# A two-layer decoder kernel: the value projection of the cross attention at other places in TensorE's order, and a last stage with one order per engine

## The chip, the cores and the metric

The kernel runs on all 8 NeuronCores of one Trainium2 chip. Each core computes 2 of the 16 batch rows, and every core runs the same program on its own data. A core has five engines that run on their own and meet by semaphores only: TensorE (PE, matmuls), VectorE (DVE), ScalarE (ACT), GpSimd (POOL) and SyncE (SP, which here only issues DMAs). The metric is the device time of one execution in microseconds (us), of the slowest core. One execution was also taken with the profiler, on every core; the profile page shows the slowest one, core 3.

## What is computed

Cut to what matters, with layernorm written `ln`:

```python
x = x + L0_attn(ln(x), ...)          # Toeplitz mixing over the 16 batch rows: silu(u) * conv(silu(v)), then Wo
x = x + L0_xattn(ln(x), ctx, ...)    # 16 heads of 8, 256 queries on 1601 context rows, q and k layernormed per head
x = x + L0_ffn(ln(x), ...)           # gate, up, down with blockwise FP4 quantise and dequantise of x, h and weights
x = x + L1_attn(ln(x), ...)          # linear recurrence over 256 tokens between two projections
x = x + L1_xattn(ctx, ctx, ln(x))    # causal softmax attention, 16 heads of 8, 256 queries
x = x + L1_ffn(ln(x), ...)           # three projections folded into one, tanh
```

x is (16, 256, 128) and ctx (16, 1601, 128), all in float32. A core holds its two batch rows transposed in `xT`, 128 features by 512 tokens; below they are called batch 0 and batch 1.

## The kernel before

The program is three stages, one after the other, each a block that all engines leave together.

**Stage one** (`stage_first`) does the Toeplitz mixing for the core's tokens. It needs the projection v of all 16 batch rows: 16 steps of two 256-column products (`project`, L307), each followed by a scaling on VectorE (L483), a Silu on ScalarE per two steps (L424) and 32 small products per two steps (`convolve`, L322). Ahead of this loop TensorE and ScalarE prepare the keys of batch 0 for the cross attention in four chunks (`keys.project`, `keys.variance`, L131 and L147; squares and roots on ScalarE), and TensorE then projects the values of batch 0 (`keys.values`, L193: chunks 0 to 3, 13 products of 128 columns), which ScalarE copies out of PSUM (`take_values`, L201). After the loop come a fold of two weights (L378, L381), three products that only keep TensorE busy (`keep_warm`, L313), the output projection (L385) and the addition to `xT` (L513).

**Stage two** (`stage_cross`) is the cross attention, and beside it batch 0's feed-forward and recurrence. It runs in steps. A group is four heads of one batch row, 8 groups in all. For each group the row maxima over the context are taken first: 16 PAIR items (L915, two 401-column products, then one VectorE reduction, L1114), spread over 13 steps. Three steps after a group's last pair its 13 SCORES items begin (L928, four products and one exponential on ScalarE, L1073), each followed two steps later by VALUES (L943). `order(step)` lists what TensorE does in a step: a pair, values, scores, a second pair where the step has one, then side work. `side_work()` and `BESIDE` put the side work to steps: keys and values of batch 1, the stacking of queries (STACK), the shift by the maxima (SHIFT, which waits for a chain over VectorE and GpSimd), the denominators (DEN), the output projection of a batch row (OUT), and the items of batch 0's layer 1. While there are no scores yet (up to step 16), `keep_warm` puts 3 to 6 bf16 products of 256 columns behind each pair (L901). PAIR and SCORES take two PSUM banks each, small items one; the least recently used bank is taken, so the order also decides who waits for whose bank.

**Stage three** (`stage_late`) is what is left: for batch 1 the feed-forward, the recurrence, the causal attention and the last feed-forward; for batch 0 the causal attention and the last feed-forward. It is a list of items, `late_order()`, and TensorE, ScalarE, VectorE and GpSimd all walk that one list, each doing its part of every item. Batch 1's chain is serial: XTOK (transposition), XNORM and XAPPLY (layernorm), XQUANT 0 to 9 (quantising, VectorE alone), XQT (transposition, L1441), GATE and UP (two products each, L1445; ScalarE exponentials and copies; VectorE products L1660), SIGMOID, HQUANT 0 to 9 (VectorE alone, L556 to L573), HQT (L1450), DOWN (L1454), MEAN and VARIANCE (L1458, L1461), RIN, a scan and ROUT (L1464, L1467), again MEAN and VARIANCE, QNATC (L1479), QSTACKA and QSTACKB (8 transpositions each, L1398). Between these stand the items of batch 0's causal attention: for each quarter q of its heads CMAX (q, j), j from 0 to 3, two at a time on TensorE (masks L1406, scores L1416), with one maximum each on VectorE (L1711); CSHIFT, which waits for a four-step split on GpSimd behind the last maximum; CEXP (two at a time, exponentials L1608); CVALUE; CDEN. After QSTACKB follows batch 1's own causal attention with the same items, and COUT, MEAN, VARIANCE and FINAL of both. Single-bank items take turns on a ring of five PSUM banks, in TensorE's order. `WAITS` puts products that only keep TensorE busy (L1792) ahead of some items.

Batch 0's own QSTACKA and QSTACKB stand in stage two, at its last side step but one.

## Time and profile before

| | |
|---|---|
| time, median of 3 runs | 360.75 us (359.94 to 362.34) |
| time of the profiled execution | 363.03 us |
| its span on the slowest core (core 3) | 361.5 us |
| spans of the 8 cores | 355.5 to 361.5 us |
| TensorE busy, core 3 | 301.0 us (83%) |
| VectorE busy | 223.2 us (62%) |
| ScalarE busy | 217.2 us (60%) |
| GpSimd busy | 79.6 us (22%) |
| mean granted TensorE clock, core 3 | 0.952 |

How to read it: times count from the start of the span. Stage one ends at 70 us, stage two begins with TensorE at 71.5 us, stage three at 277.0 us. "Busy" includes the products that only keep TensorE busy. Granted clock is the share of TensorE's full 2.4 GHz that it was given; 0.50 is the lower level, 1.2 GHz. Rows of the timeline print the start, the duration, the engine, the line, the operation with its operands and the count of instructions merged into the row; a float32 product counts twice. In brackets stands the idle time of that engine ahead of the row, and who ended it.

### The profile page before, as it was taken

The page shows a single profiled execution, that of the slowest core. Times are in us where ns is not written, and L with a number is a line of the kernel's source. Part 1 is how long each engine was busy: PE and PEld are TensorE (multiplying, and loading weights), DVE is VectorE, ACT ScalarE, POOL GpSimd, SP SyncE. Part 2 cuts the span into 40 slices and gives each one's busy share as a digit, 9 for nine tenths or more (in the row PEclk, how much of TensorE's full clock was granted, in tenths as well). Part 3 has the DMA queues.
Part 4 walks back from the last instruction along what each step waited for, and adds up shares of the span by engine and source line. Part 5 has one row for each costly group of instructions (what it writes and reads, how often), then busy time and mean ns, then how long its engine had stood idle before and what let it go on. Part 6 is the DMA issues. An engine that isn't in the chain of part 4 may idle for free. (4 is left out here: it accounts for less than half of the span.)

```text
span 361.5 us, 8953 instructions; the slowest of 8 cores (355.5 to 361.5 us)
## 1 busy us (share of the span) xinstructions
PE 301.0 (83%) x3026; PEld 140.9 (39%) x3026; DVE 223.2 (62%) x453; ACT 217.2 (60%) x358; POOL 79.6 (22%) x150
## 2 busy tenths in 40 slices
PE   7486988669988899988999899889998768788774
PEld 2224766424732233323334233324335324354342
DVE  0361875368788768787876987896216693327331
ACT  1058444256347776878785777878883462563744
POOL 5018315416400003000003052242001120113000
PEclk9759999899999999999999999999999985899997
DMA  6998222220122220000000000000000000000000
GB/s 149 278 324 276 67 78 107 105 102 10 40 86 105 106 105 21 2 3 2 0 2 3 2 2 2 2 3 2 1 2 2 1 2 1 0 2 4 2 1 29
DMA packets 6668, 18.32 MB, mean 51 GB/s; under 512 B 912, under 2 KB 2912, under 8 KB 6624
## 3 DMA queue, kind: packets, MB, share of 16 engines
q1 hardware_dynamic: 6128, 17.59, 14.7%
q8 instruction: 26, 0.43, 0.5%
q10 hardware_dynamic: 496, 0.16, 0.2%
q14 instruction: 18, 0.15, 0.1%
HBM read 15.84 MB, written 1.90 MB: 49 GB/s over the span
## 5 line engine op out<-in xcount | busy, mean ns | idle before, releaser
L1114 DVE TENSOR_REDUCE mpart<-banks 128x2 f32<-128x802 f32 x128 | 123.8, 991 | 27.1 <-PE banks L915 25.8
L1073 ACT ACTIVATE pT<-banks 128x1024 f32<-128x1024 f32 (+1 forms) x104 | 105.9, 1024 | 36.4 <-PE banks L928 35.1
L943 PE MATMUL acc<-pT,v 128*9 128x256 f32 (+1 forms) x832 | 64.4, 381 | 0.0
L915 PE MATMUL banks<-Kst,Qu 64*128 64x401 f16 x256 | 43.2, 336 | 9.4 <-ACT pT L1073 5.7
L928 PE MATMUL banks<-Qs,Kst 64*128 64x256 bf16 (+1 forms) x416 | 41.0, 274 | 3.3 <-DVE mpart L1114 2.4
L928 PEld LDWEIGHTS banks<-Qs,Kst 64*128 64x128 f16 (+1 forms) x416 | 12.9, 95 | 48.7 <-issue 48.7
L915 PEld LDWEIGHTS banks<-Kst,Qu 64*128 64x128 bf16 x256 | 14.1, 93 | 32.6 <-issue 29.1
L1711 DVE TENSOR_REDUCE c_nmax<-lring 128x2 f32<-128x256 f32 (+1 forms) x32 | 15.8, 549 | 7.9 <-PE lring L1416 7.7
L1167 POOL TENSOR_TENSOR accS<-accS,rinv 128x256 f32<-128x256 f32 x8 | 5.8, 726 | 67.6 <-ACT rinv L1057 67.6
L943 PEld LDWEIGHTS acc<-pT,v 128*9 128x9 f32 (+1 forms) x832 | 12.3, 88 | 21.4 <-issue 20.8
L483 DVE SCALAR_TENSOR_TENSOR vs<-pv,tscale,bvb 128x256 f32<-128x256 f32 x32 | 13.8, 475 | 9.0 <-PE pv L307 9.0
L424 ACT ACTIVATE vs<-vs 128x1024 f32<-128x1024 f32 x8 | 8.5, 1057 | 15.5 <-DVE vs L483 15.5
L1608 ACT ACTIVATE Kst<-lring 128x256 f32<-128x256 f32 (+1 forms) x32 | 13.8, 487 | 6.2 <-PE lring L1416 6.0
L307 PE MATMUL pv<-wvc,xcols 128*128 128x256 f32 x64 | 16.4, 391 | 0.5 <-DVE vs L483 0.5
L447 DVE BATCH_NORM_STATS2 st<-xnat 128x6 f32<-128x128 f32 x36 | 7.1, 276 | 13.3 <-DMA xnat<-in_x_rows_dram 13.3
L167 POOL TENSOR_TENSOR kn<-kU,krs 128x512 f32<-128x512 f32 (+1 forms) x8 | 8.3, 1032 | 31.6 <-ACT krs L157 30.2
L1406 PE MATMUL lring<-l_masks,identb 128*128 128x256 bf16 x64 | 13.1, 288 | 1.6 <-DVE c_nmax L1711 0.9
L1146 POOL TENSOR_TENSOR Qn<-emax,ezero 128x8 bf16<-128x8 f32 x8 | 1.8, 230 | 56.2 <-DVE emax L1119 56.2
L1671 DVE TENSOR_TENSOR l_y<-l_y,l_nrs 128x256 f32<-128x256 f32 x6 | 2.6, 431 | 16.9 <-ACT l_nrs L1584 16.9
L307 PEld LDWEIGHTS pv<-wvc,xcols 128*128 128x128 f32 x64 | 11.2, 189 | 3.2 <-issue 1.8
L901 PE MATMUL acc<-identb 128*128 128x256 bf16 x77 | 11.9, 275 | 0.0
L1600 ACT COPY Qs<-lring 128x512 bf16<-128x512 bf16 x8 | 4.7, 584 | 10.9 <-PE lring L1398 10.9
(326 smaller groups left out, 474.0 us busy)
## 6 DMA issues: line engine op xcount, KB each, us to landing
Kst<-kscr SPq DMA_DIRECT2D x32, 200.1 KB
xnat<-in_x_rows_dram SPq DMA_DIRECT2D x4, 512.0 KB, 13.1
xcols<-in_x_cols_dram SPq DMA_DIRECT2D x4, 512.0 KB, 14.2
ctxT<-in_ctx_cols_dram SPq DMA_DIRECT2D x2, 800.5 KB, 10.7
kscr<-khl SPq DMA_DIRECT2D x4, 400.2 KB
wt<-in_weights_dram SPq DMA_DIRECT2D x1, 576.0 KB, 15.6
cm<-in_const_mats_dram SPq DMA_DIRECT2D x1, 512.0 KB, 14.3
wp<-in_wp_dram SPq DMA_DIRECT2D x2, 256.0 KB, 10.3
```

Of the source, the lines that this page charges most:

```text
L307: ins = nc.tensor.matmul(pv[:, m % 2, k, :], xcols[:, 2 * m + k, :], wvc[:, :], start=True, stop=True)
L424: nc.scalar.activation(vs[:, n % VSB, :, :], vs[:, n % VSB, :, :], ACT.Silu).then_inc(v_in, 1)
L483: ins = v.scalar_tensor_tensor(out=vs[:, m // 2 % VSB, t % 4, :], in0=pv[:, m % 2, k, :], scalar=scale[:, t:t + 1], in1=bvb[:, :], op0=ALU ...
L901: mm(out, g.identb[:, :], g.identb[:, :].unsqueeze(1).broadcast_to([P, 2, P]), start=True, stop=True, skip_group_check=True)
L915: ins = mm(out[:, o, 0:UCOL], Qu[b][64 * o:64 * o + 64, 2 * q + i, P * half:P * half + P], keys.Kst[b][64 * o:64 * o + 64, 2 * q + i, 400 ...
L928: ins = mm(out[0:r, o, L * i:L * i + L], keys.Kst[b][64 * o:64 * o + 64, 2 * q + i, P * kt:P * kt + r], Qs[b][64 * o:64 * o + 64, 2 * q + ...
L943: ins = mm(acc[32 * i:32 * i + HD + 1, 0:L], keys.v9[b][0:r, kt, 4 * q + i, :], pT[s % PBUF][0:r, i % 2, L * (i // 2):L * (i // 2) + L], s ...
L1073: activation(pT[s % PBUF][0:r, :, :], two_banks("SCORES", s)[0:r, :, :], ACT.Exp).then_inc(exp_done, 1)
L1114: v.tensor_reduce(mpart[gr % 2][:, half, 2 * i:2 * i + 2, c], two_banks("PAIR", n)[:, :, 0:UCOL], AX.X, ALU.max)\
L1406: mm(part, identb, self.masks[:, mask, :].unsqueeze(1).broadcast_to([P, 2, P]), start=True, stop=False, skip_group_check=True)
L1608: activation(dst, src[:, 0:w], ACT.Exp).then_inc(self.exped, 1)
L1711: v.tensor_reduce(dst, src[:, 0:w].rearrange("p (i k) -> p i k", i=2), AX.X, ALU.max, negate=True).then_inc(self.maxed, 1)
```

## The change

It has three parts. In stage one the values of batch 0 are no longer projected ahead of the loop: chunk 0 goes behind the fold's first product at the end, chunk 1 behind the output projection, chunks 2 and 3 into the first side work of stage two. Two groups of four wide products that only keep TensorE busy stand around the last `keys.variance`; the three `keep_warm` products at the end go. The roots of the layernorm statistics move on ScalarE from behind the keys to chunk 1 of them. The table load for exponentials moves behind the folds' copies, and the Toeplitz matrix is built in two operations for eight.

In stage two both pairs of a step with two come first; one product less is put behind each pair of the opening steps, and six each ahead of QNAT and the first STACK; OUT of the last group comes two steps earlier and its last multiplication by the reciprocal is VectorE's, not GpSimd's; batch 0's QSTACKA and QSTACKB go to stage three.

In stage three each engine has its own list: batch 1's chain is the same on all, and a table gives, for TensorE, ScalarE (and GpSimd) and VectorE apart, behind which item of the chain each piece of batch 0's causal attention stands. Three items of batch 0's end move within batch 1's causal attention.

```diff
@@ stage_first, TensorE
                         pe.wait_ge(keys.ksq_in, n + 1)
                         keys.project(pe, n + 1, pk[:, 0, :])
+                    if n == 3:
+                        warm(WARM_LAST)
                     need(pe, keys.krs_ln, n)
                     keys.variance(pe, n, pk[:, 1, :])
...
-                pe.wait_ge(keys.krs_ln, 4)
-                for n in range(4):
-                    need(pe, keys.v9_in, n - 1)
-                    keys.values(pe, n, pk[:, n % 2, :])
+                warm(WARM_LAST)
...
-                pe.wait_ge(keys.v9_in, 4)
+                pe.wait_ge(keys.krs_ln, 4)
                 nc.tensor.matmul(pk[:, 0, 0:P], wt[:, F2, :], wt[:, F3, :], start=True, stop=True).then_inc(prod, 1)
+                keys.values(pe, 0, pk[:, 1, :])
                 convolve(NV - 1)
                 pe.wait_ge(fold, 1)
-                nc.tensor.matmul(pk[:, 1, 0:P], wt[:, F1, :], w23[:, :], start=True, stop=True).then_inc(prod, 1)
-                keep_warm(3)
+                nc.tensor.matmul(pk[:, 0, 0:P], wt[:, F1, :], w23[:, :], start=True, stop=True).then_inc(prod, 1)
...
                 ins.then_inc(out_mm, 1)
+                pe.wait_ge(keys.v9_in, 1)
+                keys.values(pe, 1, pk[:, 1, :])
@@ stage_first, ScalarE: the block from wait_ge(small, 3) to the exponential of sd moves into the key loop at n == 1
-                for n in range(4):
-                    keys.take_values(act, nc.scalar.copy, n, pk[:, n % 2, :])
...
-                act.preload_act_table_set(LN_EXP)
                 act.wait_ge(prod, 4)
                 nc.scalar.copy(w23[:, :], pk[:, 0, 0:P]).then_inc(fold, 1)
+                keys.take_values(act, nc.scalar.copy, 0, pk[:, 1, :])
                 act.wait_ge(prod, 5)
-                nc.scalar.copy(g.w123[:, :], pk[:, 1, 0:P]).then_inc(prod_in, 1)
+                nc.scalar.copy(g.w123[:, :], pk[:, 0, 0:P]).then_inc(prod_in, 1)
+                act.preload_act_table_set(LN_EXP)
+                keys.take_values(act, nc.scalar.copy, 1, pk[:, 1, :])
@@ side_work
-    for kind, n in (("CENTRE", 0), ("QMM", 0), ("QVAR", 0), ("KEY", 4), ("QNAT", 0), ("VAR", 4), ("STACK", 0), ("KEY", 5)):
+    for kind, n in (("CENTRE", 0), ("QMM", 0), ("QVAR", 0), ("KEY", 4), ("VAL", 2), ("QNAT", 0), ("VAR", 4), ("VAL", 3), ("STACK", 0),
+                    ("KEY", 5)):
...
-            add(after_scores(gr, 5), "OUT", gr // 4)
+            add(after_scores(gr, 5 if gr < GROUPS - 1 else 3), "OUT", gr // 4)
@@ BESIDE
-          + at_steps(query_items(0), [TAIL + 12, TAIL + 14, TAIL + 16, TAIL + 18, TAIL + 18]))
+          + at_steps(query_items(0)[0:3], [TAIL + 12, TAIL + 14, TAIL + 16]))
@@ stage_cross, order(step)
-            return pairs[0:1] + values + scores + pairs[1:] + side.get(step, [])
+            return pairs + values + scores + side.get(step, [])
@@ stage_cross, TensorE
-                                keep_warm(acc[:, L:2 * L], (3 if step in side else 5) + (step >= 9))
+                                keep_warm(acc[:, L:2 * L], (2 if step in side else 4) + (step >= 9))
...
-                            if (kind, n) in (("DEN", GROUPS - 1), ("QSTACKA", 0)):
+                            if (kind, n) in (("QNAT", 0), ("STACK", 0)):
+                                keep_warm(acc[:, L:2 * L], 6)
+                            if (kind, n) in (("DEN", GROUPS - 1), ("QNATC", 0)):
                                 keep_warm(bank(kind, n)[:, 0:L], 5)
@@ stage_cross, VectorE (GpSimd's part is now for n < GROUPS - 1)
+                    elif kind == "DEN" and n == GROUPS - 1:
+                        dve.wait_ge(rinv_in, n + 1)
+                        v.tensor_tensor(accS[:, n % 4, :], accS[:, n % 4, :], rinv[:, :], ALU.mult).then_inc(out_norm, 1)
@@ late_order
-def late_order():
+PLACES = {TENSOR: [3, 3, 18, 18, 7, 15, 15, 21, 30, 23, 29, 31, 23, 35, 37, 31, 33, 37, 38, 36, 39, 39, 40, 41, 42, 43, 44, 45],
...
+def late_order(engine):
...
+    chain = token_items(1)[0:1] + query_items(0)[3:] + [("CVAL", 1)] + token_items(1)[1:] + gate_items(1) + hidden_items(1)
+    chain += down_items(1) + recurrence_items(1) + query_items(1)
+    beside, out = {}, []
+    for piece, place in zip(PIECES, PLACES[engine]):
+        beside.setdefault(place, []).extend(piece_items(*piece))
+    for i, x in enumerate(chain):
+        out += [x] + beside.get(i, [])
+    causal, norm = causal_items(1), norm_items(0, FINISH)
+    a, b, c = (8, 13, 22)
+    out += causal[0:a] + [("COUT", 0)] + causal[a:b] + norm[0:1] + causal[b:c] + norm[1:] + causal[c:]
```

How it moves instructions is seen at three places. The first is TensorE in stage one, from the last chunks of the keys to the loop; `ksq` are the squares of the keys, `ctxT` the context, `pv<-wvc,xcols` the loop. Before:

```order
L131 MATMUL pk<-ctxT,wkh 128x65
L147 MATMUL pk<-ksq,cm 128x512
L147 MATMUL pk<-ksq,cm 128x65
L193 MATMUL pk<-wt,ctxT 128x128 x12
L193 MATMUL pk<-wt,ctxT 65x128
L307 MATMUL pv<-wvc,xcols 128x256 x10
```

And now:

```order
L131 MATMUL pk<-ctxT,wkh 128x65
L147 MATMUL pk<-ksq,cm 128x512
L289 MATMUL pv<-identb 128x512 x4
L147 MATMUL pk<-ksq,cm 128x65
L289 MATMUL pv<-identb 128x512 x4
L308 MATMUL pv<-wvc,xcols 128x256 x10
```

The 13 value products between the keys and the loop are gone, and eight bf16 products stand at the two places where TensorE waits for the keys.

The second is TensorE in stage three, from XQT (`l_ytok`) over GATE and UP (`l_wgu`) to the scores that follow; `l_masks` with `Kst,Qu` are CMAX. Before:

```order
L1441 MATMUL lring<-cm,l_ytok 128x128 x2
L1792 MATMUL lwarm<-identb 128x512 x4
L1445 MATMUL lring<-l_wgu,l_xqT 128x352 x4
L1406 MATMUL lring<-l_masks,identb 128x2x128 x2
L1416 MATMUL lring<-Kst,Qu 128x256 x4
L1406 MATMUL lring<-l_masks,identb 128x256 x2
L1416 MATMUL lring<-Kst,Qu 128x128 x4
```

And now:

```order
L1453 MATMUL lring<-cm,l_ytok 128x128 x2
L1804 MATMUL lwarm<-identb 128x512 x4
L1457 MATMUL lring<-l_wgu,l_xqT 128x352 x2
L1418 MATMUL lring<-l_masks,identb 128x256 x2
L1428 MATMUL lring<-Kst,Qu 128x128 x4
L1418 MATMUL lring<-l_masks,identb 128x2x128 x2
L1428 MATMUL lring<-Kst,Qu 128x256 x4
L1457 MATMUL lring<-l_wgu,l_xqT 128x352 x2
```

Four CMAX items now stand between the two GATE and the two UP products.

The third is VectorE in stage three, from the UP products (`q_t<-lring,q_t`) through SIGMOID (`l_h<-q_t,l_h`) into HQUANT; `c_nmax` are the maxima of CMAX. Before:

```order
L1660 TENSOR_TENSOR q_t<-lring,q_t 128x352 x2
L1711 TENSOR_REDUCE c_nmax<-lring 128x2 x4
L1664 TENSOR_TENSOR l_h<-q_t,l_h 128x352 x2
L1711 TENSOR_REDUCE c_nmax<-lring 128x2 x2
L556 TENSOR_REDUCE q_top<-l_h 128x22 x2
L558 TENSOR_SCALAR q_scale<-q_top 128x22 x2
L560 RECIPROCAL q_inv<-q_scale 128x22 x2
L562 TENSOR_SCALAR q_inv<-q_inv 128x22 x2
L564 TENSOR_TENSOR q_t<-l_h,q_inv 128x352 x2
```

And now:

```order
L1723 TENSOR_REDUCE c_nmax<-lring 128x2 x4
L1672 TENSOR_TENSOR q_t<-lring,q_t 128x352 x2
L1676 TENSOR_TENSOR l_h<-q_t,l_h 128x352 x2
L551 TENSOR_REDUCE q_top<-l_h 128x22 x2
L553 TENSOR_SCALAR q_scale<-q_top 128x22 x2
L555 RECIPROCAL q_inv<-q_scale 128x22 x2
L1723 TENSOR_REDUCE c_nmax<-lring 128x2 x2
L557 TENSOR_SCALAR q_inv<-q_inv 128x22 x2
L559 TENSOR_TENSOR q_t<-l_h,q_inv 128x352 x2
L561 TENSOR_SCALAR q_e<-q_t 128x352 x2
L563 TENSOR_SCALAR q_e<-q_e 128x352 x2
L1723 TENSOR_REDUCE c_nmax<-lring 128x2 x2
```

Four maxima come ahead of the UP products for two between XQT and them, none stand on either side of SIGMOID, and four stand inside HQUANT.

## Rows read from the trace of the kernel before

**Rows 1.** Timeline of TensorE, stage one, around the value products.

```profile
30.28 0.41 PE L147 MATMUL pk<-ksq,cm 128*128 128x65 f32 x2 [1.03 <-ACT krs L154]
31.35 2.02 PE L193 MATMUL pk<-wt,ctxT 128*128 128x128 f32 x16 [0.66 <-ACT krs L154]
...
35.87 1.89 PE L307 MATMUL pv<-wvc,xcols 128*128 128x256 f32 x8
```

**Rows 2.** Timeline of TensorE, end of stage one.

```profile
65.13 2.58 PE L313 MATMUL pv<-wvc,xcols 128*128 128x256 f32 x6
67.55 1.88 PE L385 MATMUL pu<-xnat,wt 128*128 128x512 f32 x4
```

**Rows 3.** Stretches of TensorE: bounds, length, busy (count), granted clock, DMA share, GB/s.

```profile
66.00:67.00 1.00, 1.00 (x4) 0.50 0.25 102
297.00:300.00 3.00, 2.73 (x13) 0.50 0.00 0
...
310.00:325.00 15.00, 12.03 (x108) 1.00 0.01 1
```

**Rows 4.** Waits of TensorE, 104 to 256 us: total, times, longest.

```profile
PE banks L915 <- ACT pT L1073: 5.7, 18, 0.7
...
PE banks L953 <- POOL Qn L1152: 1.3, 6, 0.2
```

**Rows 5.** Timeline of TensorE, stage three.

```profile
285.52 0.41 PE L1441 MATMUL lring<-cm,l_ytok 128*128 128x128 f32 x2 [0.16 <-DVE l_ytok L573]
...
300.39 1.51 PE L1450 MATMUL lring<-cm,l_h 128*128 128x128 f32 x6 [0.24 <-DVE l_h L573]
...
302.59 2.93 PE L1454 MATMUL lring<-l_hqT,l_wd 128*128 128x256 f32 x6
...
312.13 0.59 PE L1464 MATMUL lring<-l_y,wt 128*128 128x256 f32 x2
...
325.01 0.29 PE L1416 MATMUL lring<-Kst,Qu 64*128 64x128 bf16 x4 [0.20 <-ACT Qu L1593]
...
336.37 0.29 PE L1416 MATMUL lring<-Qs,Kst 64*128 64x128 bf16 x4 [0.60 <-ACT Qs L1600]
```

**Rows 6.** Timeline of ScalarE, stage one, the roots and the table load.

```profile
31.35 0.31 ACT L413 ACTIVATE tln<-var,eps 128x36 f32<-128x36 f32 x1
...
32.56 1.28 ACT L419 ACT_TABLE_LOAD   x1
```

**Rows 7.** Timeline of TensorE, products behind the pairs of stage two.

```profile
88.52 0.50 PE L901 MATMUL acc<-identb 128*128 128x256 bf16 x3
...
93.53 0.61 PE L901 MATMUL acc<-identb 128*128 128x256 bf16 x4
```

**Rows 8.** Timeline of TensorE, start of stage two.

```profile
76.40 0.68 PE L974 MATMUL banks<-bmat,l_nrs 128*128 128x128 f32 x4 [1.67 <-DVE l_nrs L1091]
```

**Rows 9.** Timeline of VectorE, maxima of the opening pairs.

```profile
88.70 4.61 DVE L1114 TENSOR_REDUCE mpart<-banks 128x2 f32<-128x802 f32 x5 [0.39 <-PE banks L915]
```

**Rows 10.** Timeline of TensorE, end of stage two.

```profile
273.20 1.05 PE L1398 MATMUL banks<-identb,Qn 128*128 128x128 bf16 x16 [0.20 <-DVE Qn L1705]
274.10 1.95 PE L994 MATMUL banks<-accS,wp 128*128 128x256 f32 x8
277.04 0.41 PE L1437 MATMUL lring<-cm,xT 128*128 128x128 f32 x2 [1.00 <-PEq L876]
```

**Rows 11.** Timeline of GpSimd, the last multiplication by the reciprocal.

```profile
273.64 0.72 POOL L1167 TENSOR_TENSOR accS<-accS,rinv 128x256 f32<-128x256 f32 x1 [16.52 <-ACT rinv L1057]
```

**Rows 12.** Timeline of VectorE, end of stage two and stage three.

```profile
276.15 0.42 DVE L1105 TENSOR_TENSOR xT<-banks,xT 128x256 f32<-128x256 f32 x1 [1.09 <-PE banks L994]
...
288.77 1.12 DVE L1660 TENSOR_TENSOR q_t<-lring,q_t 128x352 f32<-128x352 f32 x2 [2.55 <-PE lring L1445]
289.90 1.95 DVE L1711 TENSOR_REDUCE c_nmax<-lring 128x2 f32<-128x512 f32 x4
...
292.65 1.27 DVE L1711 TENSOR_REDUCE c_nmax<-lring 128x2 f32<-128x512 f32 x2
```

More of the change, by code:

```diff
@@ L308, in project @@
                     ins.then_inc(v_mm, 1)
-                def keep_warm(products):
-                    for k in range(products):
-                        nc.tensor.matmul(pv[:, 0, k % 2, :], xcols[:, k, :], wvc[:, :], start=True, stop=True)
                 def convolve(n):
@@ L1164, in _ @@
                             other_parts(pool, nc.gpsimd, n)
-                        elif kind == "DEN":
+                        elif kind == "DEN" and n < GROUPS - 1:
                             pool.wait_ge(rinv_in, n + 1)
@@ L1217, in quantise_down @@
             quantizer.dve(dve, k, [self.w[:, first:first + FF // 2], self.w[:, first + FF // 2:WIDE]], self.quantised)
-def late_order():
-    tops = lambda q: [("CMAX", (0, q, j)) for j in range(4)]
-    exps = lambda q: [[("CSHIFT", (0, q))]] + [[("CEXP", (0, q, j)), ("CEXP", (0, q, j + 1))] for j in (0, 2)]
-    one = lambda items: [[x] for x in items]
-    flat = lambda lists: [x for items in lists for x in items]
-    tokens, hidden, gates, down = token_items(1), hidden_items(1), gate_items(1), down_items(1)
-    causal = causal_items(1)
-    out = tokens[0:1] + [("CVAL", 1)] + tops(0) + tokens[1:3]
-    out += flat(woven(one(tokens[3:]), exps(0))) + tops(1)[0:2]
-    out += gates[0:5] + tops(1)[2:] + tops(2)[0:2] + gates[5:] + tops(2)[2:] + [("CVALUE", (0, 0))]
-    out += flat(woven(one(hidden[0:8]), exps(1) + exps(2))) + hidden[8:]
-    centre, variance, r_in, r_out = recurrence_items(1)
-    out += down[0:3] + tops(3)[0:2] + down[3:] + [centre] + tops(3)[2:] + [variance, ("CVALUE", (0, 1)), ("CDEN", (0, 0))]
-    out += exps(3)[0] + [r_in] + exps(3)[1] + [r_out] + exps(3)[2]
-    centre, variance, natural, *stacks = query_items(1)
-    out += [centre, ("CVALUE", (0, 2)), variance, ("CDEN", (0, 1)), natural, ("CVALUE", (0, 3)), ("CDEN", (0, 2))]
-    out += stacks + [("CDEN", (0, 3))]
-    out += causal[0:8] + [("COUT", 0)] + causal[8:17] + norm_items(0, FINISH)[0:1] + causal[17:24] + norm_items(0, FINISH)[1:] + causal[24:]
@@ new lines, with piece_items @@
+TENSOR, SCALAR, VECTOR = range(3)
+PLACES = {TENSOR: [3, 3, 18, 18, 7, 15, 15, 21, 30, 23, 29, 31, 23, 35, 37, 31, 33, 37, 38, 36, 39, 39, 40, 41, 42, 43, 44, 45],
+          SCALAR: [5, 5, 16, 16, 12, 13, 16, 20, 23, 25, 28, 30, 29, 34, 39, 31, 33, 37, 41, 35, 39, 39, 41, 43, 42, 43, 45, 45],
+          VECTOR: [4, 5, 17, 17, 11, 12, 13, 25, 29, 30, 33, 33, 28, 34, 36, 34, 34, 41, 33, 28, 37, 41, 41, 45, 39, 45, 45, 45]}
+def piece_items(what, q, half):
+    if what in ("TOP", "EXP"):
+        return [("CMAX" if what == "TOP" else "CEXP", (0, q, 2 * half + o)) for o in range(2)]
+    return [("C" + what, (0, q))]
@@ L1813, in _ @@
             def _(act):
-                for kind, key in order:
+                for kind, key in late_order(SCALAR):
                     late.act(act, kind, key, bank)
@@ L1822, in _ @@
                     nc.vector.memset(t[:, :], 0.0).then_inc(acc_zeroed, 1)
-                for kind, key in order:
+                for kind, key in late_order(VECTOR):
                     late.dve(dve, kind, key, bank)
@@ L1828, in _ @@
                 late.query_slots_pool(pool, 1)
-                for kind, key in order:
+                for kind, key in late_order(SCALAR):
                     late.pool(pool, kind, key)
@@ L1858, in _ @@
                     nc.vector.memset(g.eps[:, n:n + 1], v)
-        order = late_order()
+        order = late_order(TENSOR)
         all_items = late_in_cross() + order
```

27 lines of the change are left out of this document (16 added, 11 removed).

## The prediction

> **What bounds the kernel now.** The page is of the slowest core, core 3, and everything below is worked out on it. I read the timelines of all engines, stage by stage, and the waits. No engine sets the pace throughout. Ahead of the loop of stage one the path goes through ScalarE's roots of the keys, then through the values: TensorE begins the last variance of the keys at 30.28, the values at 31.35, and the loop only at 35.87 [rows 1]. What comes from memory is there by then, and so are the statistics. At the stage's end TensorE runs three useless products from 65.13 and the output projection from 67.55 [rows 2], part of it at half clock [rows 3]. In stage two TensorE is nearly always busy, with small waits [rows 4]. Stage three up to batch 1's second stacks is a serial chain: 285.52 (XQT) to 300.39 (HQT) is VectorE's, 300.39 to 312.13 (RIN) changes hands, and the scores of batch 1's own attention start at 325.01 [rows 5]. In it TensorE falls to half clock, at 297 to 300 it has 0.50 [rows 3]; it comes back before 310.
>
> **The change part by part.**
>
> *Loop of stage one.* The values went from 31.35 to the loop's start. The roots of the statistics take ScalarE 1.21 (31.35 to 32.56, [rows 6]); put behind chunk 1 of the keys they push the last two chunks back, by 1.0, since ScalarE has 0.2 of idle time there. The last variance then stands at 31.3. Its 0.25 of issue and four products of 512 columns follow: a 256-column one costs 0.61 less 0.50, so 0.11 [rows 7], four wide ones 0.9. The loop starts at 32.4 for 35.87: **-3.45**. VectorE's scale needs those roots, which are done before the last variance now, so it isn't late; the table load of 1.28 [rows 6] ends at about 33.9, before the first Silu can start. GpSimd's split of the keys now overlaps the loop for longer. At half clock both groups of wide products double, and of that 1.0 is on the path: -2.4.
>
> *End of stage one.* Chunk 0 takes 1.0 (16 entries take 2.02, [rows 1], 8 half of it), 0.5 of it in time that TensorE idles. Without the useless products the output projection follows the gating, 65.1 to 67.0 for 67.55 to 69.4. Behind it stand chunk 1 with 1.0 and its copy with 0.7, where before there was an addition, also 0.7: the stage ends at 68.7 for 70.3, -1.6. At half clock, which before had 66 to 67 [rows 3], projection and chunk 1 double: +0.7. I take **-0.5**, between them, since half clock lasted over part of it.
>
> *Start of stage two.* Chunks 2 and 3 (1.0 and 0.4) and six products each (0.7) go into two waits of TensorE, the one of 1.67 for VectorE [rows 8] and one like it ahead of the first STACK: nothing on full clock. Without that cover they cost 3.
>
> *Opening pairs.* One product less behind 20 pairs is 20 times 0.11, of which 0.55 comes back, as the five behind the 21st pair now come before the first useful scores: **-1.65**. VectorE takes 4.61 for five pairs, 0.92 each, and stands idle for 0.39 ahead of them [rows 9], so it doesn't bind yet. Bounds -2.2, and 0 if the chain behind the maxima binds.
>
> *Pairs first.* The last two pairs of a group share a step. The second now comes ahead of values and scores, so its maxima and GpSimd's split are 1.0 earlier, and the six waits of 1.3 in sum at SHIFT [rows 4] go: **-1.0**. The banks are handed round otherwise: TensorE's waits of 5.7 for exponentials [rows 4] could shrink or grow by a third, 2 either way.
>
> *End of stage two.* The 16 transpositions of 1.05 [rows 10] leave. The output projection begins behind DEN; its last quarter (0.49 of 1.95) waits for the multiplication. That starts at 273.64 and took GpSimd 0.72 [rows 11]; VectorE takes 0.42 for as many elements [rows 12]. So the last quarter runs 274.2 to 274.7 and the addition ends at 275.2, for 276.57: **-1.4**. If the multiplication is no faster, -1.1.
>
> *Stage three*, from its start. (a) The transpositions and ScalarE's 1.0 copy of them stand ahead of XNORM; two maxima come behind XAPPLY, not ahead. XQT is 0.5 later. (b) XQT to HQT was 14.87. UP now waits for four scores, which wait for two GATE; VectorE does four maxima (1.95, [rows 12]) and then UP's 1.12. That ends 6.0 behind XQT, for 4.4 (289.90 less 285.52). The 1.86 and 1.2 of maxima on either side of SIGMOID go, and 1.9 come inside HQUANT: 1.6 - 1.86 - 1.2 + 1.9 = +0.45, say +0.6 for hand-overs. (c) HQT to RIN was 11.74. Two CEXP now stand between the parts of HQT, two more between MEAN and VARIANCE, with ScalarE's exponentials ahead of the root: 0.55, 0.65 and 0.4, at half clock 0.9, 1.15 and 0.4. The 0.95 for which CSHIFT and two products held RIN up goes: +1.4 at half clock. At full clock the same stretch gives back about half of the 1.51 and 2.93 of HQT and DOWN [rows 5] and of two norm products, 2.8 in sum: 1.6 - 0.95 - 2.8 = -2.2. (d) In the second norm ScalarE has two exponentials ahead of the root, and two CDEN stand between the stacks: +0.9. Sum (a) to (d): **+3.4** at half clock, **-0.2** at full clock. I take **+1.9**. In HQUANT TensorE has nothing to do for over 3 us (between the scores that its banks let through and CSHIFT of quarter 2), longer than its waits there before, so I expect the half clock again; but not all the way to RIN.
>
> *Batch 1's attention.* A norm product of batch 0 goes into TensorE's 0.60 wait for ScalarE's copy [rows 5], another into a like one: **-0.4** (0 to -1).
>
> Sum: -3.45 - 0.5 - 1.65 - 1.0 - 1.4 + 1.9 - 0.4 = **-6.5**. The profiled execution took 363.03, so its like would take 356.5; the median of the runs is 360.75, 2.3 less, and becomes 354.25. I say 354.3.
>
> **The rivals.** *A, stage three keeps its clock.* The added products would fill TensorE enough; (a) to (d) then give -0.2, 2.1 less: 352.2, and with the end of stage one at full clock too 351. For it: more products stand around HQT. Against it: the pause in HQUANT.
>
> *B, the pairs get in each other's way.* Two pairs in a row ahead of values delay exponentials by 0.3 in three of 13 steps; if TensorE waits for ScalarE's banks a third more and the SHIFT waits are only moved, +3.0: 357.3. For it: 18 waits for ScalarE [rows 4]. Against: TensorE's sequence of bank users is the same but for the side work, a double pair between two scores.
>
> *C, slower.* The half clock lasts from HQUANT to the second stacks. Besides (a) to (d) at +3.4 it then also holds for 312 to 325, where TensorE is busy for 12.03 of 15 us at full clock [rows 3]; doubling half of what is on the path adds about 7. Stage three loses 10.4, the rest wins 8.4: 362.8. It decides from where stage three loses 8.4 us, with the clock still at half when RIN is past. Against: before, the clock came back by 310 with the same kind of gaps.
>
> The Trainium skill ("TensorE: Matmul & The Clock Gate", What's actually happening) has it that the throttled state is the default and activity releases it. The drop at 297 agrees. By that rule, taken at its strictest, C would come and the time would be 362.8; it speaks against an order that leaves TensorE without work in HQUANT.
>
> *D, the first stage gives little.* If the loop's start is held by something hidden (ScalarE, the split on GpSimd), only half of 3.45 is won: 356.0.
>
> **How the numbers follow.** The forecast 0.52, A 0.18, B 0.12, C 0.06, D 0.12. The forecast's own range is 352.5 to 356.5. A, B and D reach to 351 and 357.3; the bounds of the single terms (end of stage one 1.2 either way, opening pairs 1.65, pairs' banks 2, stage three 1.5 up) widen this to 350.0 and 359.0. About 1% is what a measurement of this kernel can tell from no change, so faster is below 357.1, slower above 364.4. Faster takes all of the forecast and of A but its edge, most of D and some of B: 0.79. Same takes the rest of B and D and most of C: 0.18. Slower 0.03.
>
> **What would show it.** The loop starts 3 to 3.5 earlier than its core did; stage three starts 7 to 9 earlier than 277.04; the SHIFT waits on GpSimd are gone; XQT comes 9.0 behind the start of stage three, HQT 24.5. A granted clock of 1.00 from XQT to RIN would be A, of 0.50 beyond RIN C. I am wrong if the loop starts no earlier, or if stage two takes longer from first to last scores.

## The result, and the profile after

| | before | changed |
|---|---|---|
| median of the runs | 360.75 us | 357.25 us |
| ratio (95% interval) | | 0.9895 (0.9862 to 0.9929) |
| profiled execution | 363.03 us | 356.79 us |
| span of the slowest core | 361.5 us (core 3) | 355.2 us (core 6) |
| mean of the eight spans | 357.6 us | 353.9 us |

The change makes the kernel faster by 1.05%; the medians differ by 3.5 us, for the 6.5 forecast. The ratio leaves out one of the changed kernel's five runs, 370.96 us with two cores at a granted clock below 0.9, and the median holds it. The time lies in the range stated (350.0 to 359.0), but above the forecast's own range (352.5 to 356.5), 3.0 above the forecast, and 0.15 above the 357.1 below which the prediction would have called it faster. The profiled executions differ by 6.24, almost the sum that was worked out on them; the medians do not. Both numbers mislead until they are taken apart by stage and by core.

The table gives each stretch between two marks, worked out on every core from its timeline. A mark is the start of an operation of TensorE or VectorE, or the end of the named last one; "the rest" ends with ScalarE's last operation, 2.4 ahead of the span's end. The columns are medians over the eight cores, the difference of the means, and the term forecast.

| stretch | before | changed | means | forecast |
|---|---|---|---|---|
| first product of the keys | 14.12 | 13.70 | +0.22 | 0 |
| to the loop | 18.43 | 14.24 | -3.27 | -3.45 |
| the loop, first to last product | 24.85 | 25.00 | +0.29 | 0 |
| to the end of the addition to x | 9.81 | 7.64 | -1.82 | -0.5 |
| to the first pair's maximum | 12.04 | 12.04 | +0.30 | 0 |
| first to last pair's maximum | 163.64 | 161.00 | -2.08 | -2.65 |
| to the last exponential | 25.05 | 25.19 | +0.15 | 0 |
| to stage three | 7.02 | 5.82 | -1.20 | -1.4 |
| to XQT | 8.49 | 9.14 | +0.69 | +0.5 |
| XQT to HQT | 14.87 | 18.33 | +3.63 | +0.6 |
| HQT to RIN | 10.01 | 10.01 | -0.53 | -2.2 to +1.4 |
| RIN to batch 1's first scores | 12.88 | 13.71 | +0.81 | +0.9 |
| the rest | 33.86 | 32.98 | -0.94 | -0.4 |

The means sum to -3.75, close to what the median gained (3.5). Stage three up to batch 1's first scores took 45.9 to 48.0 and takes 51.1 to 52.6: in the mean it loses 4.6 of the 8.4 that everything else wins.

Timeline of TensorE, core 6 of the changed kernel, the end of the keys and the loop's start; it answers to [rows 1]:

```profile
29.31 0.41 PE L147 MATMUL pk<-ksq,cm 128*128 128x65 f32 x2 [0.69 <-ACT krs L154]
29.56 1.03 PE L289 MATMUL pv<-identb 128*128 128x512 bf16 x4
30.42 1.89 PE L308 MATMUL pv<-wvc,xcols 128*128 128x256 f32 x8
```

The loop stands 1.11 behind the last variance, for 5.59 before (core 3). The same engine at the end of stage one and the start of stage two; these rows answer to [rows 2] and [rows 8]:

```profile
60.17 1.96 PE L380 MATMUL pu<-xnat,wt 128*128 128x512 f32 x4 [0.61 <-DVE xnat L503]
...
70.07 0.68 PE L970 MATMUL banks<-bmat,l_nrs 128*128 128x128 f32 x4 [0.50 <-DVE l_nrs L1089]
```

Stretches of core 6 in the columns of [rows 3], ahead of the clock the busy times of PE, PEld, DVE, ACT and POOL:

```profile
60.00:68.00 8.00, 5.88 (x24) 3.70 (x25) 4.84 (x21) 4.08 (x10) 2.17 (x6) 1.00 0.25 103
...
224.00:228.00 4.00, 4.00 (x30) 1.08 (x22) 2.80 (x4) 2.58 (x4) 0.60 (x1) 0.57 0.02 4
...
289.00:292.00 3.00, 0.06 (x2) 0.00 (x0) 3.00 (x8) 1.08 (x2) 1.08 (x1) 1.00 0.00 0
292.00:302.00 10.00, 7.16 (x35) 4.48 (x36) 2.44 (x6) 2.74 (x8) 2.01 (x4) 0.66 0.00 0
```

The end of stage one has the full clock now; every core of the kernel before had half of it somewhere between 58 and 74 us. In stage two cores 2, 6 and 7 have a stretch at half clock that begins between 221 and 224: the pairs take 162.4 to 162.6 there, 161.0 on the others. No core had that in the execution of the kernel before; e10 below has it with stage two as before, so it isn't the change's. Stage three has 3 us with next to nothing on TensorE, then half the clock.

TensorE's waits in stage two, core 6, where [rows 4] show core 3 of before:

```profile
PE banks L911 <- ACT pT L1071: 3.5, 13, 0.7
...
PE banks L924 <- ACT pT L1071: 2.4, 5, 0.8
...
PE banks L949 <- POOL Qn L1153: 0.5, 2, 0.2
```

SHIFT's waits on GpSimd fell from 1.3 to 0.5; those for exponentials stay (5.9 for 5.7 and 0.3), and have partly moved from pairs to scores.

The end of stage two on core 6, VectorE's timeline (answers to [rows 11, 12]): the multiplication is its own now, and the addition is over at 268.19, 0.47 ahead of stage three as before.

```profile
266.42 0.43 DVE L1102 TENSOR_TENSOR accS<-accS,rinv 128x256 f32<-128x256 f32 x1 [0.65 <-ACT rinv L1055]
267.77 0.42 DVE L1106 TENSOR_TENSOR xT<-banks,xT 128x256 f32<-128x256 f32 x1 [0.92 <-PE banks L990]
```

The great loss, in TensorE's timeline of stage three on core 6 (answers to [rows 5]):

```profile
277.95 0.41 PE L1453 MATMUL lring<-cm,l_ytok 128*128 128x128 f32 x2 [0.20 <-DVE l_ytok L568]
...
288.67 0.39 PE L1428 MATMUL lring<-Qs,Kst 64*128 64x256 bf16 x4
294.59 0.58 PE L1410 MATMUL lring<-identb,Qn 128*128 128x128 bf16 x4 [5.54 <-POOL Qn L1774]
294.97 1.49 PE L1804 MATMUL lwarm<-identb 128*128 128x512 bf16 x3
296.25 0.63 PE L1462 MATMUL lring<-cm,l_h 128*128 128x128 f32 x2
```

TensorE stands for 5.54 at the shift of quarter 2 (L1410), for GpSimd. HQT (L1462) is behind it in TensorE's order, and so are three products that only keep TensorE busy. What HQT itself needs was ready long before, in VectorE's timeline of the same stretch:

```profile
289.37 1.28 DVE L1723 TENSOR_REDUCE c_nmax<-lring 128x2 f32<-128x512 f32 x2
290.57 0.95 DVE L565 TENSOR_TENSOR q_t<-q_t,q_e 128x352 f32<-128x352 f32 x2
291.44 0.95 DVE L567 TENSOR_TENSOR q_t<-q_t,q_e 128x352 f32<-128x352 f32 x2
292.31 0.95 DVE L568 TENSOR_TENSOR l_h<-q_t,q_scale 128x352 f32<-128x352 f32 x2
```

It is done at 293.26, HQT comes at 296.25: 1.33 go by until the shift can run, and 1.66 with the shift and the three products, at half clock. And GpSimd, which splits the maxima in four operations:

```profile
290.92 2.43 POOL L1768 TENSOR_TENSOR Qn<-c_nmax,c_zeros 128x8 bf16<-128x8 f32 x1 [5.93 <-DVE c_nmax L1723]
293.49 0.20 POOL L1770 TENSOR_TENSOR c_nres<-c_nmax,Qn 128x8 f32<-128x8 f32 x1
```

The first takes 2.43 on all eight cores, and the same one takes 0.23 at 283.43. It ends at 293.35, 0.09 behind the last of VectorE's six products with both operands in SBUF. The Trainium skill ("SBUF — State Buffer", SBUF: two separate sides) says that VectorE with two SBUF inputs and GpSimd share a pair of ports under a lock, and the loser waits in full; the trace agrees (2.43 for 0.23), with a wait that here goes on over several instructions of VectorE in a row.

### The profile page after: what moved, and what is told of

The parts are those of the page before. It is cut to its first block and busy times, and to the rows that moved or that the text cites. A ratio compares the mean times of both kernels' runs of the same rounds, so it can differ in the third digit from the quotient of the medians.

```text
span 355.2 us, 8936 instructions; the slowest of 8 cores (352.7 to 355.2 us)
## 1 busy us (share of the span) xinstructions
PE 296.5 (83%) x3020; PEld 137.1 (39%) x3020; DVE 223.9 (63%) x448; ACT 216.2 (61%) x358; POOL 80.9 (23%) x149
## 5 line engine op out<-in xcount | busy, mean ns | idle before, releaser
L911 PE MATMUL banks<-Kst,Qu 64*128 64x401 f16 x256 | 42.1, 337 | 8.2 <-ACT pT L1071 3.5
L443 DVE BATCH_NORM_STATS2 st<-xnat 128x6 f32<-128x128 f32 x36 | 7.1, 276 | 12.1 <-DMA xnat<-in_x_rows_dram 12.1
L1418 PE MATMUL lring<-l_masks,identb 128*128 128x256 bf16 x64 | 12.7, 281 | 2.2 <-DVE c_nmax L1723 1.3
L1410 PE MATMUL lring<-identb,Qn 128*128 128x128 bf16 x64 | 5.6, 224 | 9.5 <-POOL Qn L1774 8.6
L308 PEld LDWEIGHTS pv<-wvc,xcols 128*128 128x128 f32 x64 | 11.3, 189 | 3.5 <-issue 2.1
```

The source lines that it names most:

```text
L308: ins = nc.tensor.matmul(pv[:, m % 2, k, :], xcols[:, 2 * m + k, :], wvc[:, :], start=True, stop=True)
L911: ins = mm(out[:, o, 0:UCOL], Qu[b][64 * o:64 * o + 64, 2 * q + i, P * half:P * half + P], keys.Kst[b][64 * o:64 * o + 64, 2 * q + i, 400 ...
L1410: ins = tr(out[:, :].bitcast(BF16)[:, L * i + P * k:L * i + P * k + P], src[:, k, h:h + 2, :].rearrange("p h r -> p (h r)"), identb)
L1418: mm(part, identb, self.masks[:, mask, :].unsqueeze(1).broadcast_to([P, 2, P]), start=True, stop=False, skip_group_check=True)
```

## The experiments

The ratios are to the kernel before, run beside each on the same chip. Stretches are of one profiled execution of each kernel, as medians over the cores unless a range is given.

### 1 and 2: why HQT is late

```diff
 # e1: SHIFT and first EXP of quarter 2, TENSOR and SCALAR lists
-  31, 33
+  34, 35
 # e2: second half of TOP of quarter 2, VECTOR list
-  29
+  32
```

> The changed kernel, but the shift of quarter 2 and its first two exponentials stand behind the second and third HQT on TensorE and ScalarE (GpSimd with ScalarE), no longer ahead of the first. In the changed kernel HQT comes 18.3 us behind XQT on every core, VectorE is done with the last product of HQUANT 3 us before HQT, and TensorE waits 5.5 us for GpSimd at the shift. Theory H, HQT stands behind that shift in TensorE's order: XQT to HQT falls to 15.4, start of stage three to batch 1's first scores from 51.3 to 48.7, some of it given back by the later exponentials, and the time falls from 357.25 by 2.5, to 354.7. Rival W, it is VectorE's own added work inside HQUANT: XQT to HQT stays above 17.5 and the time within 0.5 of 357.25.

> The changed kernel, but VectorE takes the last two maxima of quarter 2 behind the last HQUANT, not behind the seventh. GpSimd's first operation of the split lasted 2.43 us on all eight cores of the changed kernel, over six products of VectorE with both operands in SBUF, and ended 0.09 behind the last of them. Theory L, GpSimd can't read while those products run back to back: it now starts when they are over, takes 0.23, and although the maxima end 2.6 us later, the shift and HQT come no more than 0.5 later than in the changed kernel; time 357.3 to 357.8. Rival, the operation is slow of itself (first one after a long idle time): it lasts 2.4 again, HQT comes 2.6 later, time 359.8.

e1: ratio 0.9852 (0.9807 to 0.9897). XQT to HQT is 15.46 on five cores, 16.8 to 17.0 on three that also had half the clock at 276. TensorE, core 2:

```profile
290.81 1.08 PE L1462 MATMUL lring<-cm,l_h 128*128 128x128 f32 x4 [3.75 <-DVE l_h L568]
292.00 0.58 PE L1410 MATMUL lring<-identb,Qn 128*128 128x128 bf16 x4
...
294.56 2.65 PE L1466 MATMUL lring<-l_hqT,l_wd 128*128 128x256 f32 x6
```

HQT now waits for VectorE. So the hold was 2.9 of the 3.46 by which XQT to HQT had grown, and the remaining 0.6 is the forecast's term. But the stage gains only 1.2 (50.05 for 51.26): HQT to RIN rises from 10.0 to 11.5, since the shift now stands between the parts of HQT, and DOWN, which comes earlier, runs at half clock (2.65; 1.56 on core 6 of the changed kernel). The stage was to take 48.7, so that expectation was missed, and the intervals of this ratio and the changed kernel's overlap.

e2: ratio 0.9909 (0.9873 to 0.9945). GpSimd on core 4:

```profile
291.15 0.23 POOL L1768 TENSOR_TENSOR Qn<-c_nmax,c_zeros 128x8 bf16<-128x8 f32 x1 [8.55 <-DVE c_nmax L1723]
```

The same operation, later, takes 0.23. The maxima are taken 2.6 later in VectorE's order and HQT comes 0.4 later (18.73 for 18.33, five cores; 20.0 to 20.3 with half clock at 276). Theory L holds: the operation isn't slow of itself, it was held while VectorE's products ran. But HQT gains nothing by it: the maxima taken early are held for 2.2 (2.43 less 0.23) by VectorE's products, taken late they are 2.6 later. Of the two runs only e1, with the shift behind HQT in TensorE's order, frees HQT.

### 3 and 4: the parts of the change

```diff
 # e3: late_order(engine) returns the list of before for every engine:
+out = tokens[0:1] + query_items(0)[3:] + [("CVAL", 1)] + tops(0) + tokens[1:3]
 # e4: stages two and three as before; of stage two's edits only VAL 2, VAL 3 and
 # the six products each ahead of QNAT and STACK stay
```

> The changed kernel with the one list of stage three of the kernel before, all four engines walking it; batch 0's two stacks stand in it behind XTOK. Stages one and two are those of the changed kernel. Theory, the lists per engine are what costs: the stretch from the start of stage three to batch 1's first scores takes 46.4 to 48.4 by the clock, for 51.3 to 52.6 now, batch 1's own attention 0.9 more, and the time is 354. Rival, the stacks moved into stage three, or its earlier start, cost the 4.6 us: the stretch stays above 50 and the time at 357.

> The kernel before with the edits of stage one alone (values behind the folds, roots at chunk 1 of the keys, wide products, the table load, the Toeplitz matrix in two operations), and values 2 and 3 with their two groups of six products at the start of stage two. Theory, stages add: the loop starts 14.2 behind TensorE's first keys for 18.4, its end to the addition of x takes 7.3 for 9.4, so stage two starts 4.3 earlier on average over the cores, and the time falls by 4.3 to 356.4. Rival, the start only looked earlier because the context came earlier to some cores in that one execution: 1 to 2 us, time 359.

e3: ratio 0.9833 (0.9787 to 0.988). Stage three to batch 1's first scores takes 49.06, 2.2 less than with the lists per engine, though every core had 7 to 14 us at half clock there. XQT to HQT is 14.87 again on five cores. It missed the upper bound of 48.4: HQT to RIN takes 11.74 on five cores at half clock (9.07 at full clock, in e8 below), and XQT comes 9.63 behind the start, 0.5 more than with a list for each engine. Without stage three's lists the change is worth 1.7%.

e4: ratio 0.9911 (0.9884 to 0.9938), 2.9 of 361.81, for 4.3 expected. The loop stands 14.36 behind the first keys, 13.0 to 17.9 by core, and the addition ends 7.50 behind the loop. First keys to addition wins the 4.3 expected in the mean (48.2 for 52.5), though the loop takes 25.5; stage two gives a part back. The pairs take 164.1, 0.5 more than before. The 31st maximum is where it was, 34.8 behind the first, so the added values and products cost nothing among the opening pairs; the 81st is level too (98.7), and of the 0.5 that comes behind it most (0.35) falls between the 123rd and the 125th; no run shows why. Another 1.0 goes on three cores to half the clock at 226 to 228, with the pairs in their old order.

### 5: the order of the pairs

```diff
-            return pairs + values + scores + side.get(step, [])
+            return pairs[0:1] + values + scores + pairs[1:] + side.get(step, [])
```

> The changed kernel with the second pair of a step behind the scores again, as in the kernel before. From the first to the last maximum of the pairs the changed kernel takes 161.0 us, the kernel before 163.6, the kernel with the edits of stage one alone 164.1. Theory P, the prediction's: of these 2.65 the one product less behind each opening pair is 1.65 and the order of the pairs 1.0, so the stretch takes 162.0 here and the six waits at SHIFT are back; time 1.0 more than the changed kernel. Rival, the order is worth nothing or all of it: 161.0 or 163.6. Theory on the clock: it falls at 222 to 228 on 1 to 3 cores of a run with either order, so it is not the doubled pairs that make it fall; here it should show on some core again.

Ratio 0.9956 (0.9929 to 0.9983). The pairs take 162.8 on five cores and 163.9 on the three that fell to half clock at 222 to 226. Waits of TensorE, core 3:

```profile
PE banks L911 <- ACT pT L1071: 5.2, 16, 0.7
...
PE banks L949 <- POOL Qn L1153: 1.3, 6, 0.2
```

So the order is worth 1.8, not 1.0 (162.8 less 161.0), and the product less behind the opening pairs 1.3, not 1.65 (164.1 of e4 less 162.8; it is there at the 21st maximum, 22.5 behind the first for 23.8), with 0.5 given away as in e4. The three errors cancel in the sum of 2.64. Of the order's 1.8, the waits at SHIFT are 0.8 (1.3 to 0.5); where the other 1.0 comes from isn't shown. The half clock in stage two comes with either order: e10, with stages one and two as before, has it on five cores, at 229 to 238.

### 6 and 12: who holds up the loop

```diff
 # e6: the four roots stand behind the last chunk of the keys again
 # e12: on the kernel of e11
                 for n in range(4):
+                    if n == 0:
+                        pool.wait_ge(small, 3)
                     if n == 2:
                         pool.wait_ge(small, 7)
                     keys.split(pool, n)
```

> The changed kernel with the four roots of the statistics behind the keys on ScalarE again, the values still at the end of stage one. On a core where the statistics are ready the roots at chunk 1 put the last variance back by 1.0, so the loop starts 13.2 behind TensorE's first keys for 14.2. Theory S, VectorE's scale then binds: it comes 1.0 later, the loop takes 1.0 longer (its first scalings wait for the scale), and loop start plus loop stay as they are within 0.3; time within 0.5 of the changed kernel. Rival, the whole 1.0 is won: time 1 less.

> The kernel with the clock held and the stacks in stage three (e11), where GpSimd also waits for the variance of the statistics before it splits the first chunk of the keys. In all runs with the roots at chunk 1, one to three of the eight cores start the loop 17 us behind TensorE's first keys, the others 12.7 to 15: on those cores the context came early, GpSimd splits keys while VectorE works on the statistics, and VectorE's six small operations, 1.4 us elsewhere, take 5 to 6. Theory, each of the two keeps the other out while it reads two operands from SBUF, and the roots pass the delay on to ScalarE and TensorE: with the split behind the variance those six take 1.4 to 1.6 on every core, the loop starts at most 15.2 behind the first keys everywhere, and its end comes below 41.5 behind them, for 42.3 to 43.3. The median time falls by 0.3 to 0.8, as the slow cores in this are the ones whose context came first. Rival, the statistics are late on those cores because x comes late: the six still take long or start late, 17 stays.

e6: ratio 0.9942 (0.9916 to 0.9967). TensorE on core 1:

```profile
26.25 1.89 PE L308 MATMUL pv<-wvc,xcols 128*128 128x256 f32 x8
30.87 1.97 PE L308 MATMUL pv<-wvc,xcols 128*128 128x256 f32 x8 [2.73 <-DVE vs L478]
```

The loop starts 12.5 behind the first keys, 1.75 earlier than with the roots inside, and takes 27.95 for 25.0: TensorE waits for the scalings, which wait for the roots. Loop start and loop together lose 1.2, not 0, and the time was 1.7 us more than the changed kernel's by the ratios, where it was to stay within 0.5. Theory S is right in kind: with the roots behind the keys the scale comes last on all eight cores, and the early roots win 1.2 in the median (0.7 in the mean). In the changed kernel it doesn't: on every core the scale is there at least 0.35 before the first product, as on core 6:

```profile
31.56 1.73 DVE L478 SCALAR_TENSOR_TENSOR vs<-pv,tscale,bvb 128x256 f32<-128x256 f32 x4 [0.35 <-PE pv L308]
```

The start of the loop alone is no measure.

In most runs with the early roots one to three cores have the loop 17 to 18 behind the first keys. VectorE's statistics on two cores of the changed kernel, first core 0, whose loop comes 17.1 behind:

```profile
20.90 1.00 DVE L447 TENSOR_TENSOR tmp<-st 128x36 f32<-128x36 f32 x1
...
22.28 0.97 DVE L451 SCALAR_TENSOR_TENSOR var<-tmp 128x36 f32<-128x36 f32 x1
23.16 1.28 DVE L452 TENSOR_SCALAR tmu<-tmu 128x36 f32<-128x36 f32 x1
24.55 1.13 DVE L454 SCALAR_TENSOR_TENSOR var<-tmp,var 128x36 f32<-128x36 f32 x1
```

Then core 1, with 14.25:

```profile
21.60 0.22 DVE L447 TENSOR_TENSOR tmp<-st 128x36 f32<-128x36 f32 x1
...
22.41 0.20 DVE L451 SCALAR_TENSOR_TENSOR var<-tmp 128x36 f32<-128x36 f32 x1
22.52 0.17 DVE L452 TENSOR_SCALAR tmu<-tmu 128x36 f32<-128x36 f32 x1
```

On core 0 the context came first and GpSimd splits keys from 19.3 on. Each of VectorE's last three operations there ends 0.04 to 0.06 behind one of GpSimd's:

```profile
21.96 1.23 POOL L170 TENSOR_TENSOR khl<-kn,khl 128x512 f16<-128x512 f32 x1
23.15 1.25 POOL L167 TENSOR_TENSOR kn<-kU,krs 128x512 f32<-128x512 f32 x1
24.37 1.25 POOL L168 TENSOR_TENSOR khl<-kU,krs 128x512 f16<-128x512 f32 x1
```

The price is in TensorE's row there:

```profile
27.91 0.66 PE L147 MATMUL pk<-ksq,cm 128*128 128x65 f32 x2 [4.63 <-ACT krs L154]
```

In e12 the six operations of the statistics take 1.4 from first to last on every core (4.8 on core 0 of the changed kernel), and the loop comes 12.1 to 14.4 behind the first keys (12.7 to 17.1 in e11), its end 38.6 to 40.5 (37.5 to 43.3). The mechanism is shown; the 0.3 to 0.8 that the time was to gain is not: the ratio, 0.9758 (0.972 to 0.9797) for e11's 0.9734 (0.9618 to 0.9849), doesn't tell the two apart. The cores it helps are those that had their context early.

### 7 to 11: the best parts, and the clock of stage three

```diff
 # e7: stage one, pairs, OUT and VectorE's multiplication as changed; QSTACKA and
 # QSTACKB of batch 0 in stage two, and the one list, as before; then
+out += causal[0:8] + [("COUT", 0)] + causal[8:13] + norm[0:1] + causal[13:22] + norm[1:] + causal[22:]
 # e8: on e7;  e10: on the kernel before;  e11: on e8, the stacks behind XTOK
-WAITS = {("CSHIFT", (0, 0)): 8, ("GATE", (1, 0)): 4, ("HQT", (1, 0)): 3,
+WAITS = {("CSHIFT", (0, 0)): 14, ("CSHIFT", (0, 1)): 4, ("CSHIFT", (0, 2)): 2, ("GATE", (1, 0)): 4, ("HQT", (1, 0)): 5,
 # e9: on e1, 14 and 4 ahead of the first two shifts, 16 ahead of HQT
```

> Stage one of the changed kernel; stage two of the changed kernel, but batch 0's two stacks back in it; stage three by the one list of the kernel before, with the three items in batch 1's attention at the changed kernel's places. Theory: against the one list with the stacks in stage three (0.9833 of the kernel before) the end of stage two is 1.2 longer, the start of stage three 1.15 shorter, HQT to RIN 0 to 2 shorter as the clock comes back, batch 1's attention 0.9 shorter: ratio 0.979 to 0.982. Rival, the stacks are better in stage three: ratio 0.984.

> As the kernel of the best parts, with more products that only keep TensorE busy in stage three: 14 for 8 ahead of the shift of quarter 0, 4 ahead of that of quarter 1, 2 ahead of that of quarter 2, 5 for 3 ahead of HQT. Theory C, the half clock of HQUANT follows TensorE's waits there, so it is gone, HQT to RIN takes below 9.6 (it took 9.6 to 11.75) and XQT to HQT stays 14.87: 0.5 to 2 less. Rival, the added products stand in the way of the shift and the exponentials, and the clock falls all the same: XQT to HQT 15.5 or more, time 0.5 to 1.5 more.

> The changed kernel with its lists per engine, the shift of quarter 2 and its exponentials behind HQT as in the run with HQT first, and the clock held by useless products: 14 for 8 ahead of the shift of quarter 0, 4 ahead of that of quarter 1, 16 for 3 ahead of HQT. With HQT first the start of stage three to batch 1's first scores took 49.8 to 50.5, HQT to RIN 11.5 of it at half clock. Theory, what the lists cost beyond the hold is their own: with the clock at 1.00 that stretch takes 47.6 to 48.6 (XQT to HQT 15.4, HQT to RIN 9.6 to 10.2), still 2.3 to 3.3 more than the one list's 45.3 at full clock, of which 1.7 is back at the end of stage two; ratio 0.977 to 0.982. Rival, at full clock the lists are level with the one list: 46.5 or less, ratio 0.970.

> The kernel before with nothing changed but the useless products of stage three: 14 for 8, 4, 2 and 5 for 3 ahead of the shifts of quarters 0, 1, 2 and HQT. Theory, the clock's part is its own and adds to the rest: stage three up to batch 1's first scores takes 45.3 on all cores for 45.9 to 48.0, 0.6 to 2.7 less, 1.6 on average; ratio 0.994 to 0.997. Rival, it needs the earlier stages of the changed kernel: no difference.

> The kernel of the best parts with the clock held (ratio 0.9741), but batch 0's two stacks behind XTOK in stage three as in the changed kernel. The end of stage two gets 1.7 shorter (5.82 for 7.52), XNORM to XQT 1.15 longer; with the clock held nothing else should move: 0.55 less, ratio 0.971 to 0.974. Rival, the later start of the first maxima pushes the shift of quarter 0 and the clock falls again: ratio 0.976 or more.

| run | ratio (95%) | stage three to first scores | its HQT to RIN |
|---|---|---|---|
| e7 | 0.9826 (0.9793 to 0.9859) | 45.9 to 48.1 | 9.6 to 10.5 |
| e8 | 0.9741 (0.9703 to 0.9779) | 45.3 on all | 9.07 on all |
| e9 | 0.9766 (0.9681 to 0.9851) | 48.0 to 49.7 | 9.8, once 11.3 |
| e10 | 0.9956 (0.9914 to 0.9998) | 45.3 on all | 9.07 on all |
| e11 | 0.9734 (0.9618 to 0.9849) | 46.4 on all | 9.07 on all |

e7 came out 0.0006 above what was expected for it, far less than its interval. The end of stage two is 7.52 with the stacks in it, not 7.02, so the two other edits of that end (OUT earlier, the multiplication on VectorE) lose 0.5 together. The stacks' move is worth 1.7 there and costs 0.65 (lists) to 1.1 (one list) at XQT; for e11 that makes 0.6 over e8, which the ratios can't tell.

e8 is the clearest run. Stretches before and behind HQT, of core 7 of e7 and then of core 3 of e8:

```profile
274.00:288.00 14.00, 11.21 (x83) 5.25 (x82) 9.89 (x29) 8.57 (x20) 2.21 (x8) 0.88 0.01 2
288.00:298.00 10.00, 8.65 (x40) 4.61 (x41) 4.72 (x13) 3.70 (x10) 0.00 (x0) 0.66 0.00 1
```

```profile
270.00:285.00 15.00, 12.12 (x81) 6.07 (x82) 11.20 (x39) 7.62 (x19) 1.54 (x5) 1.00 0.01 2
285.00:300.00 15.00, 11.60 (x93) 5.64 (x92) 10.87 (x31) 6.79 (x17) 2.21 (x8) 1.00 0.01 2
```

With the fourteen added products, in time in which TensorE waited, the granted clock is 1.00 from the stage's start to batch 1's first scores on all eight cores, where each core of e7 had 7 to 10 us at half. They stand in nobody's way, as HQT still waits for VectorE:

```profile
294.46 0.87 PE L1469 MATMUL lring<-cm,l_h 128*128 128x128 f32 x6 [0.99 <-DVE l_h L568]
```

The stretch gains 1.6 in the mean over e7, and the ratio 0.85%, 3.1 us; what the other 1.5 are isn't shown. In e10 the same products gain 1.6 in the stretch (45.3 for 46.9) and 0.44% of the time, so the gain doesn't need the change; its interval all but touches 1, and in its profiled execution (364.96) the loop of stage one took up to 30.9. e9 has 48.05 on the four cores that kept the full clock, 2.8 more than e8; e11, with the stacks at the same place as e9, has 46.4, so the lists alone cost 1.65 even at full clock. At 0.9741 e8 beats the changed kernel (0.9895): its interval ends below that of the changed kernel.

## Why the prediction was right, and where it was not

**Loop of stage one, -3.45.** First keys to loop gives -4.2 in the median, more than forecast: the last variance moved back by 0.6, not by 1.0 (core 2: 13.11 behind the first keys, for 12.54). That VectorE's scale isn't late held, by 0.35; e6 shows what the roots behind the keys would have cost. What failed is "so are the statistics", read on core 3: on cores 0 and 5 GpSimd's split blocks VectorE and the loop stands at 17.1. Those two and core 3 also have a loop of 25.4 to 25.6, which makes the 0.3 more in the mean. Net -2.76 in the mean with the keys' later start. Rival D did not come: first keys to addition won 4.8 in the mean.

**End of stage one, -0.5.** -1.8 in the mean, -2.2 in the median. The bound at full clock was near it (-1.6); taking a value between the bounds failed, as no core had half clock there in this execution.

**Start of stage two, 0.** +0.3 in the mean up to the first pair, and nothing among the opening pairs (e4).

**Opening pairs and pairs first, -2.65.** Measured -2.64 on five cores, out of -1.3, -1.8 and +0.5: the sum was met by luck, as both terms were mis-sized and the third, late in the stretch, was not foreseen. Three cores lose another 1.4 to 1.6 to half clock. The waits at SHIFT fell from 1.3 to 0.5 and are not gone. Rival B did not come: the waits for exponentials stayed.

**End of stage two, -1.4.** -1.2, but not as worked out: the stacks' move gives -1.7, and what was to add to it takes 0.5 back (e7).

**Stage three, +1.9.** This is the step that failed, by 2.7 in the mean. (a), +0.5, was +0.65; (d), +0.9, was +0.8. Of (b), +0.6 "for hand-overs", the working held: e1 has XQT to HQT at 15.46 for 14.87. But the working followed VectorE's work alone through HQUANT. It named the pause of TensorE and read from it a fall of the clock only; it did not ask what stands behind the shift of quarter 2 in TensorE's order, which is HQT, and what GpSimd can do beside VectorE's products. That hold is 2.9. (c) was worked out from 11.74, which three of the eight cores had; the median core had 10.01 before and has it now, between the two ends. Its terms at half clock add up to +1.5, where it says +1.4. XQT came 9.1 behind the stage's start, for 9.0; HQT 27.5, for 24.5. Rival A is out by the clock of 0.66 from 292 to 302. Rival C's half clock did not last to RIN; the stage lost 4.6 in the mean and up to 5.5 on a core, about half of C's 10.4, and by another way.

**Batch 1's attention, -0.4.** -0.9. e3, with the three items back at their old places, takes 1.0 more there in the mean, and e7, which has them at the new ones with the one list, 0.15 more, so the move of these items was worth more than forecast.

**From the profile to the median.** "The median is 2.3 less" was carried over as a constant. It was no property of the kernel: core 3 before had the latest first keys of the eight (16.89 for a median of 14.12) and was one of three with some 48.0 for stage three up to the first scores (45.9 on four others). So the 6.24 between the profiled executions holds 2.5 (6.24 less 3.75) that the average core didn't gain, and the sum of -6.5 that met it was met by chance: -3.75 is what the cores gained on average.

## What to carry to other kernels

When items get an order of their own per engine, follow for each moved item the instruction behind it on the engine that waits, and ask with which operands the releasing engine and its neighbour run at that moment. Make the sum on every core, or on the median one: the slowest core of one execution carries its luck into every difference. Where TensorE waits on a serial chain, a few useless products inside the waits can be worth more than the order: here e8's ratio is 0.9741 for 0.9826 without them.

## What the runs showed of the hardware

- VectorE and GpSimd held each other up for whole instructions here, both ways. GpSimd's 0.23 became 2.43 behind six products of VectorE in a row; VectorE's 0.17 to 0.22 on 36 columns became 0.97 to 1.28 beside GpSimd's products of 512 columns. Both delays went on to TensorE, the first as 2.2 of its wait of 5.54 for GpSimd, the second as a part of its wait of 4.63 (0.70 on core 1, which didn't have it).
- In stage three PE is busy for 12.1 of 15 us at a clock of 1.00 in e8 and for 11.2 of 14 at 0.88 in e7. The half clock came behind TensorE's waits, and with 14 more products of 0.25 us in them it was gone. The Trainium skill ("TensorE: Matmul & The Clock Gate", What's actually happening) has it that the engine's own activity releases the full clock; e8's 1.00 on eight cores agrees.
- The first product of the keys comes between 12.1 and 17.2 us after the start, in another order of the cores in each execution of these fourteen kernels. No edit here moved that.
